# Reordering a transformer block's slot order, its prologue and the load of its second phase's first unit

**Profiler page.** The page is one execution under the profiler, slowest core; times in us unless marked ns, Lnnn a source line. Parts: engine busy times, 40 slices in busy tenths (PEclk is TensorE's granted clock), DMA queues, the critical chain, the costliest instruction groups (busy, mean ns, idle before and its releaser), DMA issues. The chain is left out here.

```text
span 593.7 us, 14336 instructions
## 1 busy us (share of the span) xinstructions
PE 525.4 (88%) x5104; PEld 446.1 (75%) x5104; DVE 447.6 (75%) x1056; ACT 371.5 (63%) x588; POOL 294.1 (50%) x269
## 2 busy tenths in 40 slices
PE   2596998989898988989395889999999999999997
PEld 2375776868677776867284669989999999999997
DVE  2728798988888897976393788888878788878862
ACT  2224787776777685876223766666667666776750
POOL 0500524645444454373145456656666666666642
PEclk9978899999999999999879699999999999999999
DMA  9702038351708071232404211122221122222112
GB/s 223 184 17 67 18 109 281 89 158 40 181 3 216 3 196 28 73 81 72 116 1 125 81 45 59 63 76 79 79 79 61 63 79 79 79 79 79 36 35 72
DMA packets 52192, 52.07 MB, mean 88 GB/s; under 512 B 3608, under 2 KB 51376, under 8 KB 52152
## 3 DMA queue, kind: packets, MB, share of 16 engines
q1 hardware_dynamic: 49800, 50.06, 29.3%
q10 hardware_dynamic: 2352, 1.47, 1.1%
HBM read 34.72 MB, written 16.79 MB: 87 GB/s over the span
## 5 line engine op out<-in xcount | busy, mean ns | idle before, releaser
L1669 PE MATMUL bank<-signs,act_hi 128*128 128x256 f32 x512 | 124.0, 281 | 0.5 <-DVE act_lo L1764 0.4
L1669 PE MATMUL bank<-signs,act_lo 128*128 128x256 f32 x512 | 123.9, 281 | 0.0
L1708 ACT ACTIVATE bank<-bank,ffn_small 128x512 f32<-128x512 f32 x128 | 94.9, 752 | 38.9 <-PE bank L1657 38.9
L1764 DVE TENSOR_TENSOR act_lo<-bank,act_hi 128x512 fp32r<-128x512 f32 x128 | 86.8, 690 | 24.0 <-ACT bank L1708 21.7
L1669 PEld LDWEIGHTS bank<-signs,act_hi 128*128 128x128 f32 x512 | 96.4, 188 | 3.8 <-DVE act_lo L1764 1.2
L1669 PEld LDWEIGHTS bank<-signs,act_lo 128*128 128x128 f32 x512 | 96.4, 188 | 2.6
L1706 ACT ACTIVATE act_hi<-bank,ffn_small 128x512 fp32r<-128x512 f32 x64 | 50.0, 782 | 33.6 <-PE bank L1657 33.6
L1829 POOL TENSOR_TENSOR y<-y,y_tmp 128x256 f32<-128x256 f32 x64 | 47.3, 740 | 33.3 <-DVE y_tmp L1773 33.3
L1762 DVE CAST act_hi<-bank 128x512 fp32r<-128x512 f32 x64 | 43.8, 684 | 24.7 <-ACT bank L1708 24.7
L1657 PE MATMUL bank<-h_hi,signs 128*128 128x512 f32 x128 | 54.6, 426 | 4.3 <-PEq L171 4.3
L916 ACT COPY prob_t<-bank 128x512 f32<-128x512 f32 x64 | 34.5, 591 | 35.4 <-PE bank L543 35.4
(11 more groups left out here) (186 smaller groups left out, 1266.4 us busy)
## 6 DMA issues: line engine op xcount, KB each, us to landing
x_pair<-x_between SPq DMA_DIRECT2D x16, 512.0 KB, 3.9
out<-y SPq DMA_DIRECT2D x15, 512.0 KB, 2.9
x_pair<-in_x SPq DMA_DIRECT2D x24, 256.0 KB, 4.0
x_win<-in_x SPq DMA_DIRECT2D x16, 256.0 KB, 4.2
x_between<-x_win SPq DMA_DIRECT2D x16, 256.0 KB
x_rest<-in_x SPq DMA_DIRECT2D x8, 256.0 KB
x_between<-x_rest SPq DMA_DIRECT2D x8, 256.0 KB
f_gate_now<-gates_between SPq DMA_DIRECT2D x16, 128.0 KB, 3.7
```

The costliest lines, as they stand in the source:

```text
L1669: done = nc.tensor.matmul(result[t % 2][:, 0:E], a[:, par, f, t * P:(t + 1) * P], w2_sign[:, f, :], start=f == 0 and a is act_hi, stop=f = ...
L1708: nc.scalar.activation(bank, bank, ACT.Gelu, scale=alpha1[:, f:f + 1], bias=bias1[:, f:f + 1]).then_inc(gelu_done, 1)
L1764: nc.vector.tensor_tensor(act_lo[:, par, f, :], bank, act_hi[:, par, f, :].bitcast(F32), ALU.subtract).then_inc(act_lo_ready, 1)
```

**Timings so far.**

- time, median of 3: 589.21 us (589.14 to 594.13)
- the profiled execution: 595.77 us, its span 593.7 us
- busy in the span: TensorE 525.4 (88%), VectorE 447.6 (75%), ScalarE 371.5 (63%), GpSimd 294.1 (50%)
- prologue, 0 to 40 us: TensorE busy 20.8 us; granted clock 0.76 from 30 to 40
- middle of phase A, 135 to 170 us: TensorE busy 32.4 of 35, VectorE 29.3, ScalarE 24.7
- 290 to 300 us: TensorE busy 1.75 of 10; granted clock 0.56
- 300 to 304 us: TensorE busy 4.00 of 4; granted clock 0.50

**Task.**

```python
# x: (8, 1024, 256); c: (8, 256)
mod = silu(c) @ wmod                       # six blocks per batch: sa, ca, ga, sb, cb, gb
ga, gb = (sign(g) * max(|g|, 0.25) for g in (ga, gb))
h = layernorm(x) * (1 + ca) + sa
q, k, v = h @ Wq + bq, h @ Wk + bk, h @ Wv + bv      # 16 heads of 16
# token 0 attends to all 1024 tokens of its batch; tokens 1.. attend inside
# windows of 64 that begin every 128 tokens; the tokens between get only bo
x = x + ga * (attended @ Wo + bo)
h = layernorm(x) * (1 + cb) + sb
# feed-forward, weights replaced by sign(w) * mean|w| of the row
x = x + gb * (gelu(h @ bw1.T + b1) @ bw2.T + b2)
```

**Modification.** Six things move.

- In every slot order, TensorE's first attended rows (`window_out(b - 1, ., 0)`) come before the second half's turns, with a place in the ring to match; token 0's turn and mix (`global_turn`, `global_mix`) come later, between other work; VectorE gates those rows (`gate_out`) ahead of `invert_sums(b, 1)`.
- The prologue is put in another order on all engines: the exponential-to-silu chain comes first on VectorE, the statistics of batch 0's second half come after its first half is normalised and turned, and the low parts of batch 0 are made on VectorE instead of GpSimd.
- The query, key and small loads have semaphores of their own; Wv is loaded and split later.
- Token 0's hop of batch 0 goes into iteration 0, between the two value projections.
- The shift of batch 0's first scores is done before the iterations.
- The first unit's load of phase B is issued in iteration NB - 2 instead of NB - 1.

```diff
--- before.py
+++ after.py
@@ -25,7 +25,7 @@
 SLOTS = 4
 SCALE = float(D) ** -0.5
 EPS = 1e-5
-DVE_BEFORE, DVE_FIRST, DVE_STEPS = 19, 12, 12
+DVE_BEFORE, DVE_FIRST, DVE_STEPS = 20, 11, 12
 F_BEFORE, F_STEPS = 2, 6
 SA, CA, SB, CB = range(4)
 TOK = 512
@@ -35,8 +35,8 @@
 
 
 
-RING = ("V0", "V1", "I1", "X00", "X01", "X10", "X11", "W0", "K0", "I0", "Q0", "G", "F", "K1", "W1", "Q1")
-RING_FIRST = ("X00", "X01", "X10", "X11", "K0", "Q0", "K1", "Q1", "G")
+RING = ("V0", "V1", "I1", "X00", "X01", "W0", "X10", "X11", "K0", "I0", "Q0", "G", "F", "K1", "W1", "Q1")
+RING_FIRST = ("X00", "X01", "K0", "Q0", "K1", "Q1", "X10", "X11", "G")
 RING_LAG = {"V0": 0, "V1": 0, "I0": 0, "F": 0, "I1": -1, "W0": -1, "W1": -1}
 RING_LAST = ["A2", "T0", "T1"]
 RING_BEFORE = 22
@@ -175,7 +175,7 @@
         def sem(name):
             return ctx.enter_context(nc.semaphore(name))
 
-        WQ, WK, WV = range(3)
+        WK, WQ, WV = range(3)
         w_q = sb("w_q", [P, EC, E])
         w_v = sb("w_v", [P, EC, E])
         w_kt = sb("w_kt", [P, EC, E])
@@ -277,7 +277,8 @@
         c_loaded = sem("c_loaded")
         mod_loaded = sem("mod_loaded")
         mod_rest_loaded = sem("mod_rest_loaded")
-        qkv_loaded = sem("qkv_loaded")
+        qk_loaded = sem("qk_loaded")
+        small_loaded = sem("small_loaded")
         ident_loaded = sem("ident_loaded")
         setup_loaded = sem("setup_loaded")
         g_x_loaded = sem("g_x_loaded")
@@ -442,7 +443,7 @@
                     sp.wait_ge(x1_stored, 16 * (REST_STORES * b + WIN_STORES * (b - 1)))
                     load_rows(b, par)
                     load_gate(b, par)
-                if isinstance(b, int) and b == NB - 1:
+                if isinstance(b, int) and b == NB - 2:
                     load_unit(0)
                 if known_below(b, NB - 3):
                     sp.wait_ge(xn_ready[0], b + 3)
@@ -735,7 +736,13 @@
                     turn_probs(b - 1, 3)
                 if cur:
                     project_v(b, 0)
+                if isinstance(b, int) and b == 0:
+                    global_hop(0)
+                if cur:
                     project_v(b, 1)
+                if isinstance(b, int) and b == 0:
+                    global_hop_back(0)
+                if cur:
                     scores(b, 1)
                 if prev:
                     turn_inverse(b - 1, 1)
@@ -743,22 +750,26 @@
                     global_out()
                 if prev:
                     mix(b - 1, 1, 1 - par)
-                if cur:
-                    global_turn(b)
-
+
+                if isinstance(b, int) and b == 0:
+
+                    pe.wait_ge(gates_ready, 1)
                 if cur:
                     turn_probs(b, 0)
                 if nxt:
                     turn_x(b + 1, 1 - par, 0, 0)
                     turn_x(b + 1, 1 - par, 0, 1)
                 if cur:
+                    global_turn(b)
                     scores(b, 2)
+                if prev:
+                    window_out(b - 1, 1 - par, 0)
+                if nxt:
+                    turn_x(b + 1, 1 - par, 1, 0)
+                if cur:
                     global_mix(b, par)
                 if nxt:
-                    turn_x(b + 1, 1 - par, 1, 0)
                     turn_x(b + 1, 1 - par, 1, 1)
-                if prev:
-                    window_out(b - 1, 1 - par, 0)
                 if cur:
                     turn_probs(b, 1)
                 if nxt:
@@ -798,25 +809,25 @@
             pe.wait_ge(ident_loaded, 16)
             turn_x(0, 0, 0, 0)
             turn_x(0, 0, 0, 1)
-            turn_x(0, 0, 1, 0)
-            turn_x(0, 0, 1, 1)
-            global_tokens()
             pe.wait_ge(weights_ready, 1)
             project(0, "K0", WK, 0)
             project(0, "Q0", WQ, 0)
+            global_tokens()
+            project(0, "K1", WK, 1)
             global_queries()
-            pe.wait_ge(setup_loaded, 16 * 7)
-            pe.wait_ge(masks_ready, 1)
+            scores(0, 0)
+            project(0, "Q1", WQ, 1)
+            pe.wait_ge(masks_ready, 2)
             global_directions()
             value_bias_out()
-            scores(0, 0)
-            project(0, "K1", WK, 1)
-            project(0, "Q1", WQ, 1)
+            turn_x(0, 0, 1, 0)
+            turn_x(0, 0, 1, 1)
+            pe.wait_ge(weights_ready, 2)
+            taken("X10", 0)
+            taken("X11", 0)
+            global_scores(0, 0)
             modulations(((SB, 3), (CB, 4)), mod_rest_loaded, mod_rest_full)
             gate_products()
-            global_scores(0, 0)
-            global_hop(0)
-            global_hop_back(0)
             batches(pe, iteration)
 
         @block.scalar
@@ -971,33 +982,40 @@
                     modulate_first_unit(0)
                     modulate_first_unit(1)
 
+            def round_weights(which, src):
+
+                nc.scalar.copy(w_hi[:, which, :, :], src).then_inc(weights_rounded, 1)
+
             act.dma_start(c_t[:], ct.rearrange("(c p) b -> p c b", p=P)).then_inc(c_loaded, 16)
-            for dst, src in ((w_k, wk), (w_q[:], wq), (w_v[:], wv)):
-                act.dma_start(dst, src.rearrange("(c p) n -> p c n", p=P)).then_inc(qkv_loaded, 16)
+            for dst, src in ((w_k, wk), (w_q[:], wq)):
+                act.dma_start(dst, src.rearrange("(c p) n -> p c n", p=P)).then_inc(qk_loaded, 16)
             act.wait_ge(c_loaded, 16)
             nc.scalar.activation(c_e[:], c_t[:], ACT.Exp, scale=-1.0).then_inc(silu_exp, 1)
+            for dst, src in ((hmask[:], hmask_in), (bias_q[:], bq), (bias_k[:], bk)):
+                act.dma_start(dst, src).then_inc(small_loaded, 16)
             for dst, src in (
+                (w_v[:], wv.rearrange("(c p) n -> p c n", p=P)),
                 (w_kt[:], wkt.rearrange("(c p) n -> p c n", p=P)),
                 (w_o[:], wo.rearrange("(c p) n -> p c n", p=P)),
-                (hmask[:], hmask_in),
-                (bias_q[:], bq),
-                (bias_k[:], bk),
                 (bias_v[:], bv),
                 (bias_o[:], bo.rearrange("(a n) -> a n", a=1).broadcast_to([P, E])),
             ):
                 act.dma_start(dst, src).then_inc(setup_loaded, 16)
-            act.wait_ge(qkv_loaded, 16 * 3)
-            for which, src in ((WK, w_k), (WQ, w_q[:]), (WV, w_v[:])):
-                nc.scalar.copy(w_hi[:, which, :, :], src).then_inc(weights_rounded, 1)
-            for half in range(2):
-                for c in range(EC):
-                    modulate(0, 0, half, c)
+            act.wait_ge(qk_loaded, 16 * 2)
+            round_weights(WK, w_k)
+            round_weights(WQ, w_q[:])
+            modulate(0, 0, 0, 0)
+            modulate(0, 0, 0, 1)
             act.wait_ge(masks_ready, 1)
-            act.wait_ge(setup_loaded, 16 * 7)
+            act.wait_ge(small_loaded, 16 * 3)
             take_keys(0, 0)
+            act.wait_ge(setup_loaded, 16 * 5)
+            round_weights(WV, w_v[:])
             take_queries(0, 0)
             take_keys(0, 1)
             take_queries(0, 1)
+            modulate(0, 0, 1, 0)
+            modulate(0, 0, 1, 1)
             take_global_scores(0, 0)
             normalise_first_half(1, 1)
             batches(act, iteration)
@@ -1287,6 +1305,7 @@
 
                 if cur:
                     global_shift(b)
+                if cur and known_from(b, 1):
                     shift_scores(b, 0)
                 if nxt:
                     normalise(b + 1, 1 - par, 1)
@@ -1312,10 +1331,10 @@
                     first_unit_statistics()
                 if isinstance(b, int) and b == NB - 3:
                     mean_w1()
-                if cur:
-                    invert_sums(b, 1)
                 if prev and cur:
                     gate_out(b - 1, 1 - par, 0)
+                if cur:
+                    invert_sums(b, 1)
 
                 if cur:
                     shift_scores(b, 2)
@@ -1349,21 +1368,41 @@
                 if last:
                     take_mean_w2()
 
+            def low_parts(which, src):
+
+                dve.wait_ge(weights_rounded, which + 1)
+                return nc.vector.tensor_tensor(w_lo[:, which, :, :], src, w_hi[:, which, :, :].bitcast(F32),
+                                               ALU.subtract)
+
+            def low_first_h(c):
+
+                n, bank, nth = ring_use(f"X0{c}", 0)
+                dve.wait_ge(stage_free[bank], nth)
+                nc.vector.tensor_tensor(h_lo[:, c, :], h_full[:, c, 0:HALF], h_hi[:, c, :].bitcast(F32),
+                                        ALU.subtract).then_inc(h_lo_ready, 1)
+
+            nc.vector.memset(neg_half[:], -0.5).then_inc(constants_ready, 1)
+            nc.vector.memset(ones[:], 1.0)
             nc.vector.memset(bias_heads[:], 0.0)
             nc.vector.memset(keys[:], 0.0)
-            nc.vector.memset(ones[:], 1.0)
-            nc.vector.memset(neg_half[:], -0.5).then_inc(constants_ready, 1)
-            statistics(0, 0)
             dve.wait_ge(silu_exp, 1)
```

(55 more changed lines are left out.)

**Effect.** Faster: a run takes 3.6% less time than it did.

The changed kernel takes 569.83 us (median of 4, 567.37 to 575.09). The time against the kernel before is a ratio of 0.9637, 95% interval 0.9539 to 0.9735; the kernel before was at 591.67 us over four runs. Its profiled execution took 568.37 us with a span of 566.5 us, 27.2 us under the span of 593.7 us.

The account below looks back on a forecast made before the run. The prediction held the kernel bound by order of work in the prologue, middle batches and last batch. 9 + 7 + 11 = 27 us, cut to 24 for a slow profiled execution and the low clock, gave 565 us, range 556 to 576.

Parts of the forecast that it names:

- The prologue: Before batch 0: first projection about 8 us sooner, batch 0's value projection 9 us sooner, counted as 9 us.
- the low clock: Prologue: the low clock may eat part of the gain; one reason for taking 24 us off, not 27.
- The middle batches: Attention phase: TensorE's waits for ring bank (7.3 us) and token-0 exponential (4.8 us) mostly filled; 1 us for each of seven batches.
- The last batch: Attention's last batch: loading the first unit one batch sooner removes waits, 9 us, plus some 2 us of slow matmuls; 11 us.
- the 2 us for the clock: Last batch: some 2 us of slow matmuls at the low clock, behind TensorE's wait for late rows, would go.
- The strongest counter-case: Every batch: second half's turns wait over 3 us for VectorE's gating, taking 20 us back, about 590 us; within 1% 0.04, slower 0.01.
- a forecast sum of 27: Whole kernel: 9 us prologue, 7 us middle batches and 11 us last batch; 24 us was then taken off.

**Why the prediction was right.**

The forecast was 565 us in a range of 556 to 576, 24 us less than before; the kernel takes 569.8 us, 21.8 us less. The gain is three changes in three places: a prologue in which VectorE no longer stands 5.86 us for rows that the first projection doesn't need, middle batches in which TensorE no longer waits 1 us each for a ring bank, and a last batch in which a wait of 9.53 us for late rows is gone. Each alone, put on the kernel before, took 1.4 to 1.5% off, with intervals that stay below 1 (583.8 us with the new prologue, 585.5 us with the new slot order, 586.3 us with the sooner load, against 593.5 us for the kernel before). Added, the three would give a ratio of 0.957; together they give 0.964 (0.954 to 0.974), so the runs don't show that anything is lost between them. If something is, the profiled executions point at batch 0.

**The prologue, said to give 9 us, is the largest part and gave 10.7 us in the trace.** VectorE stood 5.86 us for the second half of batch 0's rows while the first half's rows were there. The forecast put the first projection 8 us sooner; it came 8.3 us sooner, 18.1 us where it was 26.4. That the block of statistics was the main holder is shown: the changed kernel with this block alone put back waits 5.75 us again and begins at 24.4 us, so the block holds 6.3 of the 8.3 us. The other 2 us are the rest of the new order (the weight splits, the low parts on VectorE), which no run takes apart. The loads of this prologue come from two engines' queues and keep the DMA engines busy to about 80% for the first 20 us of the kernel before. The Trainium skill, Trainium Kernel Development and Optimization, Key Constraints, says that DMAs from several issuing queues run on the same 16 engines and interleave. The trace agrees as far as both queues move data in these 20 us, with 49% and 31% of the 16 engines' time; the second half's rows, issued by 5.9 us, were used only from 16.1 us.

**Two sizes in it were off, in opposite ways, and that the sum came close is partly luck.** Batch 0's value projection was said to come 9 us sooner and came 13.8 us sooner. Behind the 8.3 us of the first projection, 3.9 us is token 0's hop with its two waits for VectorE, which stood in front of the value projection and now lies between its halves. By an estimate from the durations some 3 us more is TensorE's clock. Its 128x512 matmuls took 0.63 us each, as where 0.50 is granted (the lower level, 1.2 GHz), from 26.4 to 41.7 us in the kernel before but only from 18.1 to 22.5 us in the changed one, and 0.39 to 0.40 us after that. Nine fewer slow ones, each starting 0.43 instead of 0.23 us behind the last, make 1.8 us; the 32 score matmuls fell from 1.98 to 1.10 us and four matmuls for a bias from 1.81 to 1.11. The granted clock of the profile shows this only in part: 0.57 from 34 to 42 us before, but 1.00 from 26.4 to 34 us and from 18 to 22.5 us after, where the durations are just as long. Against these gains the turns of the second half, with a wait of 1.3 us behind them, now lie in this stretch. The forecast had the low clock down as a risk to the gain; it added to it. Why it rose 4.4 us after the first projection in one kernel and stayed low so long in the other is open.

Against this, batch 0 itself was taken as unchanged and took 33.27 us where it took 30.10. VectorE's list there begins with the gates, whose products TensorE ends 4.7 us ahead of the value projection in the kernel before, with the last key scores and the hop between, and right at it in the changed one. The gates, a maximum, the statistics and the normalisation of batch 1 stand in front of the scores TensorE needs, so it waited 5.03 us in one piece and then ran at a granted clock of 0.50 until about 57 us. Part of what the moved hop gave was thus handed back. TensorE's waits in batch 0 came to 2.7 us before, 3.4 with the prologue alone, 1.8 with the slot order alone and 5.0 with both; the batch took 1.2 us more, 1.1 us less and 3.2 us more. The 3.1 us that the two lose to each other there are one execution's, and not all of it is the wait: in two other kernels with the same 5.03 us (the statistics block put back, the attended rows put back) the low clock behind it ended sooner and the batch took 32.0 and 31.85 us.

**The middle batches, said to give 7 us, gave 6.3 us, by one of the two waits named.** The forecast took both, TensorE's wait of 1 us a batch for the ring bank of the second half's turns and 0.8 us for token 0's exponential, as fillable, with half lost to VectorE and ScalarE. At full clock a batch fell from 32.0 to 30.2 us. With the attended rows put back behind the turns it is 31.3 us; with token 0's turn put back in front it is 30.35 us. So the place of the attended rows alone gives 1.65 us of the 1.77, and token 0's order, worth 0.7 us where the rows stand in the old place, is worth 0.1 us behind it: with the exponential's wait back (4.9 us in six batches), the waits for VectorE's shifted scores fell from 5.9 to 2.4 us. That VectorE would take back part was foreseen, that it takes back one wait nearly whole was not. Batches 2 and 5 of the changed kernel's profiled execution had stretches at a lower clock (0.95 over the batch) and took 32.7 and 33.7 us; batch 5 took 33.45 us before too, at full clock, behind a wait of 2.8 us for the ring bank. What brings the low clock there stays open. The new slot order without the new prologue waited 2.4 us in batch 2 and kept full clock (31.7 us); and the same wait of 2.75 us in batch 5 was followed by full clock in the kernel before and by a lower one with the prologue alone.

**The last batch, said to give 11 us (9 for the wait, 2 for slow matmuls behind it), gave 8.1 us; the 2 us for the clock did not come.** The load was the cause of the 9.53 us wait: moved alone, it leaves 0.56 us of it and takes the last batch from 51.5 to 43.6 us. But the clock still fell. With the load alone the 64 mixes took 1.94 us, against 1.10 in other batches, with no wait over 1.3 us in the 10 us before, and the stretch behind the wait gained nothing. In the changed kernel the wait is 1.40 us, 8.1 us less, and the scores behind it run at full clock again, which with their neighbours gives back some 1.5 us; the mixes are still slow at 1.93 us. That 1.5 us is lost again, most of it in a wait of 1.16 us for VectorE's copy of token 0's mix, which the kernel before did not have, and the move of the whole batch is 8.1 us. The low clock was put down to the long wait because it stood behind it; the long wait is not needed for it, and what brings it down is not shown.

**The strongest counter-case did not happen.** The turn of the second half's last block now waits for VectorE's gating, as feared, but that shows as one wait of 2.3 us in six batches, in batch 5, where 3 us in each was the price to lose. The gating stands ahead of the sums and its rows come sooner from TensorE, which by the order of work would make it end in time; no run moves the gating alone.

**Phase B was 2.2 us shorter in the profiled execution**, which the change does not touch. It ran from 264.5 to 267.7 us over all kernels here in no order that fits what was changed, so I take nothing from it. Without it the three parts came to 25 us in the trace against a forecast sum of 27.

**What to carry to other kernels.**

In a prologue, look for an engine that waits for a late load in front of work whose data is there; that block can be moved without touching the load. A short hop between two engines in front of long work costs its waits too, here 3.9 us for four short matmuls. Where two waits stand close to each other on one engine and a second engine's chain ends at the same time, price them together: here the first gave 1.65 us a batch and the second 0.1. A wait of many us hides the next ones, so count what stands behind it before pricing its removal at full.

**What the runs showed of the hardware that was not expected.**

TensorE's granted clock fell below full with no long idle in front: with the sooner load alone the stretch from 290 to 300 us ran at 0.66, where the longest wait in the 10 us before was 1.24 us and TensorE was busy 2.20 of the 4 us around it. And the same wait did not always have the same result. A wait of 2.75 us for ScalarE in batch 5 was followed by full clock in the kernel before (eight matmuls in 1.99 us) and by a lower one with the new prologue alone (the same eight in 3.40 us). After the single idle of 5.03 us in batch 0 of the changed kernel the clock was 0.50 from 49 to 57 us; with the statistics block put back the same idle was followed by 0.50 from 56.7 to 61 us. Whether one idle costs more than two of the same sum is therefore not shown: with two of 1.61 and 3.37 us in the same place batch 0 took 31.4 us, after the single one 31.85, 32.0 and 33.3 us in three kernels.

The Trainium skill, TensorE: Matmul & The Clock Gate, Part 1, says that the clock is gated between half and full rate by how busy the array has been. The traces agree on the two levels, 0.50 and 1.00; that an idle lowers it they show in some places and not in others.
